# Three f32r products for the down projection, and rotary halves swapped by ScalarE

### Which function is being tuned?

```python
xn = _layernorm(x, axis=-1)
# attention
q = _rope(jnp.einsum('bim,ghmd->bghid', xn, w_aq))
k = _rope(jnp.einsum('bim,gmd->bgid', xn, w_ak))
v = jnp.einsum('bim,gmd->bgid', xn, w_av)
s = jnp.einsum('bghid,bgjd->bghij', q * qk_mult, k * qk_mult) - INF_APPROX * mask
o = jnp.einsum('bghij,bgjd->bghid', softmax(s), v)
r = jnp.einsum('bghid,ghdm->bim', o, w_ao)
# feed forward
h = silu(jnp.einsum('bsh,hi->bsi', xn, w_gate)) * jnp.einsum('bsh,hi->bsi', xn, w_up)
f = jnp.einsum('bsi,ih->bsh', _sparsify_2to4(h), w_down)
return x + r + f

def _rope(x):
    even, odd = jnp.split(x, 2, axis=-1)
    return jnp.concatenate([even * cos - odd * sin, even * sin + odd * cos], axis=-1)
```

### Which lines change?

The down projection takes high and low f32r parts: `w_down` is split as the other weights are, and the masked hidden values are split by ScalarE (`hidden_high`) and GpSimd (`hidden_low`). Raw weights are loaded straight into the space of their own low parts, or of buffers that are used later, instead of through shared staging buffers, some of them in halves with their own semaphores. For the rotary embedding ScalarE copies the two halves of a bank into `rot` in swapped places, and VectorE then forms two products over all 128 partitions in place of two over 64 and one over 128; the sum stays on GpSimd. The loads and the order of work on every engine are set anew, and in the first batch element a projection adds all products of a high part ahead of those of the low weights. The arrays' order of the axes changes with it (`wq_hi[:, g, h, c]`). Of the orders, ScalarE's and TensorE's of the first batch element are shown.

```diff
         wo_hi, wo_lo = sb("wo_hi", [P, G, H, M], F32R), sb("wo_lo", [P, G, H, M], F32R)
-        wd = sb("wd", [P, A, R, M])
+        wd_hi, wd_lo = sb("wd_hi", [P, A, R, M], F32R), sb("wd_lo", [P, A, R, M], F32R)
+        wk_raw, wv_raw = sb("wk_raw", [P, G, KC, D], over="wk_lo"), sb("wv_raw", [P, KC, G, D], over="wv_lo")
+        wq_raw, wo_raw = sb("wq_raw", [P, G, H, KC, D], over="wq_lo"), sb("wo_raw", [P, G, H, M], over="wo_lo")
+        wd_raw = sb("wd_raw", [P, A, R, M], over="wd_lo")
 
         cos_t, sin_t = sb("cos_t", [P, T]), sb("sin_t", [P, T])
...
-        ot_hi, ot_lo = sb("ot_hi", [P, TT, H, P], F32R), sb("ot_lo", [P, TT, H, P], F32R)
+        ot_hi, ot_lo = sb("ot_hi", [P, TT, H, P], F32R), sb("ot_lo", [P, TT, H, P], F32R, over="heads_t")
         hid = sb("hid", [P, R, T])
         mag = sb("mag", [P, R, T])
+        hid_hi, hid_lo = sb("hid_hi", [P, R, T], F32R, over="mag"), sb("hid_lo", [P, R, T], F32R, over="hid")
+        gate_raw = [sb("gate_raw0", [P, W_FREE], over="wd_hi"), sb("gate_raw1", [P, W_FREE], over="inv_row")]
+        placed["second_half"] = placed["wd_hi"] + 4 * W_FREE
...
-                sp.dma_start(wd[:], w_down.rearrange("(a p r) m -> p a r m", a=A, r=R)).then_inc(wd_loaded, 16)
-
             def first_batch():
+                load_x(0)
+                load(K1_W)
+                load(Q01_W)
                 load_identity()
-                load_x(0)
-                load(K_W)
+                load(K0_W)
+                load(Q00_W)
+                load(GATE0_W)
                 load_tables()
+                load(UP0_W)
+                load(GATE1_W)
+                load(UP1_W)
+                load_x(1)
+                load(D0_W)
                 load(O0_W)
-                load(Q0_W)
-                load(GATE0_W)
-                load(UP1_W)
-                load(UP0_W)
+                load_x(2)
+                load_x(3)
+                load(Q1_W)
+                load(V0_W)
+                load(V1_W)
+                load(D1_W)
+                load(O2_W)
+                load(O3_W)
+                load(Q3_W)
                 load(Q2_W)
-                load_x(2)
-                load(Q1_W)
-                load(V_W)
-                load_x(1)
-                load_x(3)
-                load(GATE1_W)
-                load(O2_W)
-                load(Q3_W)
-                load_down()
+                load(O1_W)
                 spread_inverses(0, 0)
-                load(O1_W)
                 spread_inverses(0, 1)
-                load(O3_W)
                 spread_inverses(0, 2)
 
...
+            def hidden_low(it, a, tiles=range(TT)):
+                n = it * A + a
+                for t in tiles:
+                    pool.wait_ge(kept_hi_ready, n * TT + t + 1)
+                    rows = slice(t * P, (t + 1) * P)
+                    pool.tensor_tensor(hid_lo[:, :, rows], hid[:, :, rows], hid_hi[:, :, rows].bitcast(F32), ALU.subtract
+                                      ).then_inc(down_ready, 1)
+
...
             def split_hi(k):
-                _, _, raw, hi, _ = pieces[k]
-                piece_loaded(act, k)
+                load, raw, hi, _ = pieces[k]
+                act.wait_ge(weight_loaded[load], 16)
+                if k in DOWN_W:
+                    for half in (GATE_W, UP_W)[DOWN_W.index(k)][0]:
+                        piece_split(act, half)
                 act.copy(hi, raw).then_inc(act_split_hi, 1)
 
...
+            def swap(it, use, order):
+                for i in range(2):
+                    wait_count(act, pj_full, it, PJ, use + i + 1)
+                    wait_count(act, rope_done, it, ROPE, order + i - 1)
+                    src = pj[i].rearrange("p (h t) -> p h t", h=2)
+                    act.copy(rot[0:HALF, i], src[HALF:D])
+                    act.copy(rot[HALF:D, i], src[0:HALF]).then_inc(swap_ready, 1)
+
+            def swap_keys(it):
+                swap(it, use_of(it, "keys"), 0)
+
+            def swap_queries(it, g):
+                swap(it, use_of(it, f"queries{g}"), 2 + 2 * g)
 
             def values_high(it):
                 for t in range(TT):
...
+            def hidden_high(it, a, tiles=range(TT)):
+                n = it * A + a
+                act.wait_ge(kept_ready, n + 1)
+                for t in tiles:
+                    rows = slice(t * P, (t + 1) * P)
+                    act.copy(hid_hi[:, :, rows], hid[:, :, rows]).then_inc(kept_hi_ready, 1)
 
...
-                split_hi(K_W)
+                split_hi(K1_W)
+                split_hi(K0_W)
+                split_hi(Q00_W)
                 xt_high(0)
-                split_hi(O0_W)
-                split_hi(Q0_W)
-                split_hi(GATE0_W)
-                split_hi(UP1_W)
-                split_hi(UP0_W)
-                split_hi(Q1_W)
-                split_hi(Q2_W)
-                split_hi(V_W)
+                split_hi(GATE01_W)
+                split_hi(Q01_W)
+                split_hi(GATE00_W)
+                swap_keys(0)
+                split_hi(UP00_W)
+                split_hi(GATE11_W)
+                split_hi(UP01_W)
+                swap_queries(0, 0)
+                split_hi(D0_W)
+                keys_high(0)
+                split_hi(UP10_W)
                 table_of("silu_and_others")
                 silu(0, 0, (0,))
-                keys_high(0)
-                split_hi(GATE1_W)
+                split_hi(O0_W)
+                split_hi(Q1_W)
+                split_hi(GATE10_W)
                 silu(0, 0, (1,))
-                split_hi(O2_W)
+                split_hi(V0_W)
+                split_hi(V1_W)
                 table_of("exp_and_others")
-                exponentials(0, 0)
+                exponentials(0, 0, (0,))
+                swap_queries(0, 1)
+                exponentials(0, 0, (1,))
                 lay_mask(0, 1, (0,))
                 p_high(0, 0, (0,))
+                split_hi(Q2_W)
                 lay_mask(0, 1, (1,))
-                p_high(0, 0, (1,))
...
@@ -732,10 +781,8 @@
 
                 for i, target in enumerate(targets):
                     src = pj[i].rearrange("p (h t) -> p h t", h=2)
-                    wait_count(dve, pj_full, it, PJ, use + i + 1)
-                    wait_count(dve, rope_done, it, ROPE, order + i - 1)
-                    dve.tensor_tensor(rot[0:HALF, i], src[HALF:D], over_heads(sin_t[HALF:D], 2), ALU.mult)
-                    dve.tensor_tensor(rot[HALF:D, i], src[0:HALF], over_heads(sin_t[0:HALF], 2), ALU.mult)
+                    wait_count(dve, swap_ready, it, ROPE, order + i + 1)
+                    dve.tensor_tensor(rot[:, i], rot[:, i], over_heads(sin_t[:], 2), ALU.mult)
                     dve.tensor_tensor(target, src, over_heads(cos_t[:], 2), ALU.mult).then_inc(rope_products, 1)
 
             def rotate_keys(it):
...
-            def project(it, use, hi, lo):
+            def project(it, use, hi, lo, pieces_of):
 
                 for i in range(2):
                     bank_free(it, use + i)
+                    if isinstance(it, int):
+                        heads = [(c, h) for h in range(2) for c in range(KC)]
+                        piece_high(pe, pieces_of[i])
+                        for c, h in heads:
+                            pe.matmul(pj[i][:, h * T:(h + 1) * T], hi(c, 2 * i + h), xt_hi[:, c],
+                                      start=(c, h) == (0, 0), stop=False, skip_group_check=True)
+                        wait_count(pe, xt_ready, it, KC, KC)
+                        for c, h in heads:
+                            pe.matmul(pj[i][:, h * T:(h + 1) * T], hi(c, 2 * i + h), xt_lo[:, c],
+                                      start=False, stop=False, skip_group_check=True)
+                        piece_split(pe, pieces_of[i])
+                        for c, h in heads:
+                            last = pe.matmul(pj[i][:, h * T:(h + 1) * T], lo(c, 2 * i + h), xt_hi[:, c],
+                                             start=False, stop=(c, h) == (KC - 1, 1), skip_group_check=True)
+                        last.then_inc(pj_full, 1)
+                        continue
                     for h in range(2):
                         for c in range(KC):
                             last = product(pj[i][:, h * T:(h + 1) * T], hi(c, 2 * i + h), lo(c, 2 * i + h),
...
             def project_down(it, a, tiles=range(TT)):
-                n = it * A + a + 1
-                pe.wait_ge(kept_ready, n)
-                pe.wait_ge(wd_loaded, 16)
+                n = it * A + a
+                if isinstance(n, int):
+                    piece_split(pe, DOWN_W[a])
                 for t in tiles:
+                    pe.wait_ge(down_ready, n * TT + t + 1)
+                    rows = slice(t * P, (t + 1) * P)
                     for r in range(R):
-                        last = pe.matmul(acc[:, t * M:(t + 1) * M], hid[:, r, t * P:(t + 1) * P], wd[:, a, r],
```

(140 more changed lines are left out.)

283 lines of the change are left out of this document (141 added, 142 removed).

### Where does the old version spend its time?

One profiled execution on the slowest core, in us unless ns is written; L12 is line 12 of the kernel. 1 busy time (PEld: TensorE's weight loads), 2 busy tenths in 40 slices (PEclk: granted clock), 3 DMA queues, 4 the chain that ended last, 5 costly groups with the idle time before them and its releaser, 6 DMA issues.

```text
span 305.2 us, 6126 instructions
## 1 busy us (share of the span) xinstructions
PE 292.0 (96%) x2109; PEld 270.5 (89%) x2109; DVE 246.9 (81%) x459; ACT 206.3 (68%) x484; POOL 147.5 (48%) x115
## 2 busy tenths in 40 slices
PE   8579899999999999999999999999999999999896
PEld 2468788999998999999999999999999999999794
DVE  3899897959979587978979677987988767997945
ACT  3789968869446877568465886668464886848441
POOL 1697998393591536035391615234292534335030
PEclk9979999999999999999999999999999999999999
DMA  7993452023030010122030020132030001120231
GB/s 218 346 311 102 168 141 81 1 71 70 5 71 2 1 55 18 39 69 62 9 71 0 0 51 20 34 71 52 19 71 0 0 25 46 34 71 26 48 71 35
DMA packets 23247, 19.72 MB, mean 65 GB/s; under 512 B 3008, under 2 KB 21952, under 8 KB 23232
## 3 DMA queue, kind: packets, MB, share of 16 engines
q1 hardware_dynamic: 23232, 19.53, 24.1%
HBM read 18.22 MB, written 1.31 MB: 64 GB/s over the span
## 4 chain that ended last, share of the span: by engine, by line
PE 78%; DVE 13%; DMA 6%; issue 2%; ACT 1%; POOL 0%; SPq 0%; DVEq 0%
PE banks L1005 20%; PE banks L1007 19%; PE banks L1006 19%; PE banks L1170 8%; PE banks L1121 6%; PE banks L1084 4%; DMA inv_row<-inverse_rows 3%; DMA inverse_rows<-row_inv_t 2%; DVE rot L737 1%; DVE rot L738 1%; DVE qt L739 1%; DMA x_sb<-in_L_attn_x_dram 1%; DVE p L694 1%; DVE wv_lo L680 1%; DVE neg_max L757 1%
## 5 line engine op out<-in xcount | busy, mean ns | idle before, releaser
L374 POOL TENSOR_TENSOR qt<-qt,rot 128x512 f32<-128x512 f32 x32 | 41.0, 1287 | 57.6 <-DVE qt L739 57.6
L391 POOL TENSOR_TENSOR ot_lo<-heads_t,ot_hi 128x512 fp32r<-128x512 f32 x30 | 38.6, 1288 | 40.6 <-ACT ot_hi L512 40.6
L772 DVE TENSOR_TENSOR pt_lo<-banks,pt_hi 128x512 fp32r<-128x512 f32 x48 | 32.2, 681 | 17.6 <-ACT pt_hi L505 17.6
L482 ACT ACTIVATE p<-banks,neg_max 128x256 f32<-128x256 f32 x64 | 29.7, 490 | 18.6 <-DVE neg_max L757 18.6
L1005 PE MATMUL banks<-xt_hi,wq_hi 128*128 128x256 f32 x128 | 37.1, 290 | 3.1 <-POOL wq_lo L363 2.4
L1005 PE MATMUL banks<-wo_hi,ot_hi 128*128 128x256 f32 x128 | 37.6, 294 | 0.3 <-DVE ot_lo L806 0.3
L505 ACT CAST pt_hi<-banks 128x512 fp32r<-128x512 f32 x48 | 28.3, 597 | 12.1 <-PE banks L1121 11.8
L1007 PE MATMUL banks<-xt_hi,wq_lo 128*128 128x256 f32 x128 | 36.3, 283 | 0.0
L1006 PE MATMUL banks<-xt_lo,wq_hi 128*128 128x256 f32 x128 | 36.3, 283 | 0.0
L1007 PE MATMUL banks<-wo_hi,ot_lo 128*128 128x256 f32 x128 | 35.9, 281 | 0.0
L1006 PE MATMUL banks<-wo_lo,ot_hi 128*128 128x256 f32 x128 | 35.9, 281 | 0.0
(11 more groups left out here) (132 smaller groups left out, 934.9 us busy)
## 6 DMA issues: line engine op xcount, KB each, us to landing
inv_row<-inverse_rows SPq DMA_DIRECT2D x16, 512.0 KB, 5.0
x_sb<-in_L_attn_x_dram SPq DMA_DIRECT2D x4, 256.0 KB, 5.9
wd<-in_L_ffn_w_gate_dram SPq DMA_DIRECT2D x2, 512.0 KB, 6.0
inv_row<-in_L_attn_w_aq_dram SPq DMA_DIRECT2D x2, 512.0 KB, 8.4
wd<-in_L_ffn_w_down_dram SPq DMA_DIRECT2D x1, 1024.0 KB, 5.0
stage<-in_L_attn_w_ao_dram SPq DMA_DIRECT2D x2, 512.0 KB, 5.2
out_dram<-x_sb SPq DMA_DIRECT2D x3, 256.0 KB, 2.2
p<-in_L_attn_w_ak_dram SPq DMA_DIRECT2D x1, 512.0 KB, 4.3
```

The source lines that it names most:

```text
L374: pool.tensor_tensor(target, target, rot[:, i], ALU.add).then_inc(rope_done, 1)
L391: pool.tensor_tensor(ot_lo[:, t], heads_t[:, t], ot_hi[:, t].bitcast(F32), ALU.subtract).then_inc(o_ready, 1)
L482: e = act.activation(p1[:, h], s1[:, h // 2, h % 2 * T:(h % 2 + 1) * T], ACT.Exp, bias=neg_max[:, 1, h:h + 1], accum_out=row_sum[:, g % 2, ...
L772: dve.tensor_tensor(pt_lo[:, j], tp[(5 * g + j) % 2].rearrange("p (h q) -> p h q", h=H), pt_hi[:, j].bitcast(F32), ALU.subtract).then_inc( ...
```

### What were the times without the change?

| | before |
|---|---|
| median of 3 runs | 307.49 us (306.55 to 308.67) |
| the profiled execution | 306.97 us, span 305.2 us |
| TensorE matmul busy | 292.0 us (96%) |
| VectorE busy | 246.9 us (81%) |
| ScalarE busy | 206.3 us (68%) |
| GpSimd busy | 147.5 us (48%) |
| chain that ended last | PE 78%, DVE 13%, DMA 6%, issue 2%, ACT 1% |

### What was predicted before the run?

The prediction took TensorE to bound the kernel and summed -6 us (down projection), -3 us (first batch element) and +2 us (ScalarE's fuller list) to -7 us, giving 300.5 us, with a range of 294 to 307.

### Faster or slower?

The edit cost 5.8% of the run time.

The kernel after takes 324.54 us (median of 4 runs, 323.35 to 326.63) beside 307.95 us before (the three runs given above and one more). The ratio is 1.0577, with a 95% interval of 1.0544 to 1.0611. The profiled execution has a span of 322.7 us, 17.5 us above the 305.2 us of before.

The account below looks back on a forecast made before the run.

Parts of the forecast that it names:

- TensorE sets the time, and what counts is whether the others keep up: Steady stretch of 71 us: TensorE busy 70.93, VectorE 58.58, ScalarE 47.34, so work taken from TensorE's list counts.
- The first batch element gains 3 us by earlier loads and halves of weights: First batch element: earlier loads, halved weights and products begun before low parts are ready win back about 3 us.
- The down projection saves 6 us: Down projection: as f32r a half falls from 3.5 to 2.8 us; eight halves save about 6 us on TensorE.
- ScalarE gets 48 + 10 us more and still fits; 2 us charged: Rotary copies add 48 us, hidden values 10; ScalarE reaches about 62 of 71 us, banks freed later, 2 us charged.
- The prediction's own rival: ScalarE's strict order delays banks and probabilities: TensorE loses 0.4 us at 40 banks, about 314 us; slower-by-over-1% chance 0.13.

### Why was the prediction wrong?

The prediction was 300.5 us, faster by 2%; measured were 324.5 us. The main cause is in neither of the two parts that give the change its name, the f32r down projection and the swap by ScalarE, but in what came with them: the new loads and the new lists of work on every engine. With both parts undone, and only loads, places and lists left as in the change, the kernel took 323.4 us beside 307.1 us before, 16.2 of the 16.6 us. When the lists of the loop and of the tail were then put back to the old ones, it took 315.5 us: 7.9 us are the loop's and tail's lists, and the remaining 8.7 us lie in the first batch element. That doesn't show that the two parts gain anything in the old lists: each of them put into the old lists alone, at places chosen once, made the kernel slower (336.5 us with the swap, 322.4 us with the f32r down projection), and both together in the old lists were not run.

- **TensorE sets the time, and what counts is whether the others keep up.** Right for the kernel before, where TensorE is busy 70.9 of 71 us of a steady stretch and the chain that ended last lies on it for 78% of the span. After the change it is busy 68.4 of 71 us, and that chain lies on it for 10%, on GpSimd for 26% and on ScalarE for 18%, with 34% of time in which the profile shows nothing that was waited for: the others don't keep up.
- **The first batch element gains 3 us by earlier loads and halves of weights.** This is the step that failed. The first batch element took 72.1 us in place of 63.7. The prediction read the old gaps and took it that earlier loads close them, and didn't ask what the new lists put in between. The old gaps, 2.4 and 1.5 us of waits for low parts of weights from GpSimd, are indeed gone, but the new lists give much of that work to VectorE: with both parts undone its subtractions of weights take 15.3 us (7.2 before) and GpSimd's 12.4 (29.4 before). VectorE is then busy 38.8 of 40 us from 20 to 60 us, and of the 11.7 us that TensorE waits in the first batch element 9.7 are for VectorE: 7.4 us for the rotation of key and query banks, and 2.3 us for low parts of probabilities, ahead of which its list has the mask of the hidden values. A full ScalarE isn't needed for the loss: with both parts undone it was busy 34.7 of those 40 us (34.0 before) and the first batch element took 71.0 us. In the change itself, with the copies for swaps and splits, ScalarE was busy 39.3 of 40 us and VectorE 35.1. After such waits TensorE's granted clock was at the lower of its levels, 1.2 GHz, in two more places. The windows 10 to 20, 20 to 30, 30 to 40, 40 to 60 and 60 to 80 us have mean clocks of 0.84, 0.99, 0.87, 0.98 and 0.91; (1 - clock) times length gives 1.6 + 0.1 + 1.3 + 0.4 + 1.8 = 5.2 us after, beside 1.7 us before, an estimate. No run put one of loads, weight subtractions and order back by itself in the first batch element, so which of them causes the 8.7 us stays open: VectorE's added work is a reading of the trace, not shown by a run.
- **The loop's new order wasn't priced at all.** It costs 7.9 us with its tail, shown by putting the old lists back. With the new lists and both parts undone TensorE waits 2.0 us in a pass of the loop, half of it for the heads' low part from GpSimd and half for query banks that VectorE rotates; with the old lists put back it waits 0.2.
- **The down projection saves 6 us.** The mechanism is right: 64 float32 instructions run as 128 passes, and three f32r products are shorter. The size was twice too large. From the first product of a half to the next product of another kind it is 128.49 to 131.76 us = 3.27 us before, and 107.10 to 110.04 = 2.94 us after, 0.33 us for a half and 2.6 us for eight; the prediction had 0.7 us for a half. And the chain behind it was left out: the masked values go to ScalarE and then GpSimd before TensorE may start, and it waits 0.67 us for the low part in a loop pass. With float32 put back the changed kernel took 320.2 us, so in it the f32r form costs 4.4 us; without the swap the same step made no clear difference (323.4 us with float32, 322.9 with f32r).
- **ScalarE gets 48 + 10 us more and still fits; 2 us charged.** The loads were right: the two copies take 46.4 us and the hidden values 9.6, and ScalarE stands at 60.8 of 71 us. The charge depends on the lists. Put into the old lists alone, the swap made the kernel 336.5 us; in the new lists it took 3.2 us off with a float32 down projection, and with the f32r one it added 1.6 us, which is within the spread of the runs. The prediction's own rival, that ScalarE in its strict order holds up TensorE, is what happens with the swap alone in the old lists (a 3.34 us wait of TensorE behind the copies of two query banks), but in the change itself undoing the swap gives back only those 1.6 us.

One half of the down projection in TensorE's timeline and the product that follows it, before and then after:

```profile
128.49 3.62 PE L1170 MATMUL banks<-wd,hid 128*128 128x256 f32 x16
131.76 0.47 PE L1005 MATMUL banks<-xt_hi,wg_hi 128*128 128x256 f32 x1
```

```profile
107.10 0.38 PE L1066 MATMUL banks<-wd_hi,hid_hi 128*128 128x256 f32 x1 [0.67 <-POOL hid_lo L396]
...
110.04 0.28 PE L1066 MATMUL banks<-xt_hi,wg_hi 128*128 128x256 f32 x1
```

The Trainium skill's page "TensorE: Matmul & The Clock Gate" has ScalarE, VectorE and GpSimd work off their queues in strict order (the table at its head). The traces agree: with the swap alone in the old lists, the heads' rounding, listed behind the copies of two query banks, began at 124.59 us, as the last copy ended (123.98 + 0.58 us).

### What carries over to other kernels?

A change that rewrites the lists of work on every engine is several changes: price the lists as one of them, and undo the named parts one at a time before the gain or loss is put down to them. Where the busiest engine hardly waits, as TensorE here before the change, look at each of its operands and ask which other engine's list has what ahead of it; a shorter product behind a longer chain of copy and subtraction can cost more than it saves. Moving one wait forward, or work to an idler engine, has to be read for the wait that it makes next: here the copies of one query bank pair moved ahead in ScalarE's list, and five weight copies moved from ScalarE to GpSimd, left the changed kernel at 327.0 us each, about 2.5 us slower by the medians and no faster in either case.

### What was not expected of the hardware?

A VectorE product with both inputs in SBUF and GpSimd's work slow each other. Before, the products read PSUM and a sum of 128x512 took a median of 1288 ns; after, the product reads `rot` and the sine table in SBUF. The lines' own durations, min/median/max in ns, of before and then of after:

```profile
L374 POOL TENSOR_TENSOR qt<-qt,rot x32: 1266/1288/1302, 21.9 to 273.2; 128x512 f32<-128x512 f32 x32
```

```profile
L785 DVE TENSOR_TENSOR rot<-rot,sin_t x40: 673/691/1675, 14.4 to 286.6; 128x512 f32<-128x512 f32 x40
L378 POOL TENSOR_TENSOR qt<-qt,rot x32: 1281/1670/2276, 22.5 to 288.3; 128x512 f32<-128x512 f32 x32
```

The sum's median rises to 1670 ns, and a product of 0.69 us takes up to 1.68. It comes with the swap and not with the lists: with the swap undone and the rest of the change kept, the sum's median is back at 1288 ns. The Trainium skill's page "SBUF — State Buffer", section "SBUF: two separate sides", states that a VectorE operation with two SBUF inputs and a GpSimd operation that reads SBUF take a shared port pair in turn, one fully blocked by the other. The trace agrees: a product that began at 67.41 us, 0.28 us into a GpSimd subtraction of 1.28 us, took 1.55 us and ended 0.55 us after it. What it costs the kernel was not measured by itself.
